# Key and query weights and the first context columns split inside the last two experts; LayerNorm applied on ScalarE; four tiles' rows loaded inside attention

## What was changed

The first 1,024 context columns, the query weights and the key bias are loaded in layer 0's experts, beside the key weights that already were. Six splits of 128x512 (`ahead`) are made there, four in expert 6 and two in expert 7, into tiles that the projection then uses. In the projection VectorE takes the LayerNorm statistics group by group, and ScalarE applies them (x times rstd plus shift) in place of VectorE; GpSimd makes the shift. `AHEAD` goes from 2 to 4.

```diff
@@ experts_layer0
+        def ahead(e, k):
+            if isinstance(e, int) and e == E - 2:
+                return k
+            return NG + k if last(e) and k < 2 else None
                 sp.dma_start(w_first[:], io["wK"]...)
+                sp.dma_start(lead_ctx[:], io["ctxT"][:, 0:2 * GT]...)
+                sp.dma_start(lead_wq[:], io["wQ"]).then_inc(keep["lead_in"], 16)
+                sp.dma_start(lead.bk[:], io["bK"]).then_inc(keep["lead_in"], 16)
 # ScalarE, after each unit's gelu and rounding
+                        i = ahead(e, unit // KF)
+                        if i is not None and unit % KF == 2:
...
+                            raw, hi, lo = lead.chunk(w_first, lead_wq, lead_ctx, i)
+                            a.activation(hi, raw, ACT.Copy).then_inc(lead.hi_done, 1)
 # VectorE, after each k's four rests and the weighing
+                        i = ahead(e, k)
+                        if i is not None:
+                            raw, hi, lo = lead.chunk(w_first, lead_wq, lead_ctx, i)
+                            v.wait_ge(lead.hi_done, i + 1)
+                            v.tensor_tensor(lo, raw, hi.bitcast(F32), ALU.subtract).then_inc(lead.lo_done, 1)
@@ project_layer1
 # GpSimd, per group k
-                ln.gpsimd(g)
-                g.wait_ge(wq_hi_done, 1)
-                g.tensor_tensor(wq_lo[:], wq, wq_hi[:].bitcast(F32), ALU.subtract).then_inc(wq_lo_done, 1)
+                for k in range(NG):
+                    cols = slice(GB * k, GB * k + GB)
+                    ln.gpsimd(g, k, k + 1)
+                    g.wait_ge(ln.rstd_done, k + 1)
+                    g.tensor_tensor(shift[:, cols], ln.mv[:, cols, 0], ln.rstd[:, cols], ALU.mult).then_inc(flipped, 1)
+                    g.wait_ge(flipped, k + 1)
+                    g.tensor_scalar(shift[:, cols], shift[:, cols], -1.0, None, ALU.mult).then_inc(shifted, 1)
 # TensorE
-                    if i == 0:
-                        t.wait_ge(wk_lo_done, 1)
-                    if i == NG:
-                        t.wait_ge(wq_lo_done, 1)
-                    t.wait_ge(lo_done, i + 1)
+                    if i >= 2:
+                        t.wait_ge(lo_done, i - 1)
 # ScalarE
-                a.wait_ge(wk_in, 16)
-                a.activation(wk_hi[:], wk, ACT.Copy).then_inc(wk_hi_done, 1)
-                round_group(0)
-                round_group(1)
-                a.wait_ge(w_in, 16 * 6)
-                a.activation(wq_hi[:], wq, ACT.Copy).then_inc(wq_hi_done, 1)
-                a.activation(bq8[:], bq[:], ACT.Copy, scale=float(DK) ** -0.5).then_inc(bq8_done, 1)
-                a.wait_ge(bq8_done, 1)
+                def normalise(k):
+                    a.wait_ge(shifted, k + 1)
+                    for n in range(GB * k, GB * k + GB):
+                        a.activation(ln.xn[:, n, :], x[:, n, :], ACT.Identity, bias=shift[:, n:n + 1],
+                                     scale=ln.rstd[:, n:n + 1]).then_inc(ln.xn_done, 1)
                 for i in range(2 * NG):
                     odd_units(i)
+                    if i < NG:
+                        normalise(i)
+                    if i == 0:
+                        a.wait_ge(w_in, 16 * 4)
+                        a.activation(bq8[:], bq[:], ACT.Copy, scale=float(DK) ** -0.5).then_inc(bq8_done, 1)
+                        a.wait_ge(bq8_done, 1)
                     if i == 1:
                         a.wait_ge(wv_in, 16)
                         a.activation(wv_hi[:], wv, ACT.Copy).then_inc(wv_hi_done, 1)
                     if i + 2 < 2 * NG:
                         round_group(i + 2)
 # VectorE
-                v.wait_ge(wk_hi_done, 1)
-                v.tensor_tensor(wk_lo[:], wk, wk_hi[:].bitcast(F32), ALU.subtract).then_inc(wk_lo_done, 1)
-                rest_group(0)
-                ln.statistics(v, x)
-                rest_group(1)
-                v.wait_ge(w_in, 16 * 6)
                 for i in range(2 * NG):
+                    if i < NG:
+                        ln.statistics(v, x, GB * i, GB * i + GB)
                     even_units(i)
-                    if i < NG:
-                        ln.normalise(v, x, i)
                     if i == 1:
+                        v.wait_ge(w_in, 16 * 4)
                         v.wait_ge(biased, 1)
                         v.tensor_tensor(bias_rows[:], bias_ps[:, 0:D], bo_rows[:], ALU.add).then_inc(bias_done, 1)
                     if i + 2 < 2 * NG:
                         rest_group(i + 2)
@@
-AHEAD = 2
+AHEAD = 4
```

More of the change, by code:

```diff
@@ L720, with __init__, high, chunk @@
 UNITS = NG * KF
+H1, DK = 16, 64
+HD = H1 * DK
+NC = HD // P
+HQ = 4
+NQ = H1 // HQ
+class Lead:
+    def __init__(self, nc, ctx):
+        def high(n, shape):
+            return ctx.enter_context(nc.sbuf_tensor(f"lead_{n}", shape, F32R, side="right"))
+        self.wk_hi, self.wk_lo = high("wk_hi", [P, HD]), high("wk_lo", [P, HD])
+        self.wq_hi, self.wq_lo = high("wq_hi", [P, HD]), high("wq_lo", [P, HD])
+        self.hi, self.lo = high("hi", [P, 2, GT]), high("lo", [P, 2, GT])
+        self.bk = ctx.enter_context(nc.sbuf_tensor("lead_bk", [P, NC], F32, side="right"))
+        self.hi_done, self.lo_done = nc.alloc_semaphore("lead_hi_done"), nc.alloc_semaphore("lead_lo_done")
+    def chunk(self, raw_wk, raw_wq, raw_ctx, i):
+        half = slice(FF * (i % 2), FF * (i % 2) + FF)
+        if i < 2:
+            return raw_wk[:, i, :], self.wk_hi[:, half], self.wk_lo[:, half]
+        if i < 4:
+            return raw_wq[:, half], self.wq_hi[:, half], self.wq_lo[:, half]
+        return raw_ctx[:, i - 4, :], self.hi[:, i - 4, :], self.lo[:, i - 4, :]
 def experts_layer0(nc, io, keep):
@@ L759, in experts_layer0 @@
         empty, empty_zero, empty_done = sb("b_empty", [P, ROW]), sem("b_empty_zero"), sem("b_empty_done")
+        lead, lead_ctx, lead_wq = keep["lead"], sb("b_lead_ctx", [P, 2, GT]), sb("b_lead_wq", [P, HD])
         emptied = sem("b_emptied")
@@ L803, in _ @@
                 sp.dma_start(w_first[:], io["wK"].rearrange("c (i f) -> c i f", i=2)).then_inc(keep["wk_in"], 16)
+                sp.dma_start(lead_ctx[:], io["ctxT"][:, 0:2 * GT].rearrange("c (k t) -> c k t", k=2)
+                             ).then_inc(keep["lead_in"], 16)
+                sp.dma_start(lead_wq[:], io["wQ"]).then_inc(keep["lead_in"], 16)
+                sp.dma_start(lead.bk[:], io["bK"]).then_inc(keep["lead_in"], 16)
                 def refill(e, b):
@@ L938, in body @@
                             gate.scalar_turned(a, tr_ps[:, 1, :])
+                        i = ahead(e, unit // KF)
+                        if i is not None and unit % KF == 2:
+                            if i == 0:
+                                a.wait_ge(keep["wk_in"], 16)
+                                a.wait_ge(keep["lead_in"], 48)
+                            raw, hi, lo = lead.chunk(w_first, lead_wq, lead_ctx, i)
+                            a.activation(hi, raw, ACT.Copy).then_inc(lead.hi_done, 1)
                     round_inner(e, UNITS - 1)
@@ L1032, in _ @@
                 add_to_x(3)
[L1035 to L1039, removed]
 def head(q, j):
@@ L1088, in project_layer1 @@
         spare = keep["payload"][:].rearrange("p i n c -> p (i n c)")
-        ctxT, wq = spare[:, 0:TOK], spare[:, TOK:TOK + HD]
+        ctxT = spare[:, 0:TOK]
         ctx_in = [sem(f"c_ctx_in{k}") for k in range(NG)]
@@ L1092, in project_layer1 @@
         ln.place_xn(nc, ctx)
[L1093 to L1097, removed]
+        wv = keep["w_first"][:].rearrange("p i f -> p (i f)")
+        lead = keep["lead"]
+        wk_hi, wk_lo, wq_hi, wq_lo = lead.wk_hi, lead.wk_lo, lead.wq_hi, lead.wq_lo
+        hi, lo = lead.hi, lead.lo
+        shift, shifted, flipped = sb("c_shift", [P, NB]), sem("c_shifted"), sem("c_flipped")
+        bq, bk, bv, bq8 = sb("c_bq", [P, NC]), lead.bk, sb("c_bv", [P, NC]), sb("c_bq8", [P, NC])
         bo_rows, bias_rows = sb("c_bo_rows", [P, D]), sb("c_bias_rows", [P, D])
-        hi, lo = sb("c_hi", [P, 2, GT], F32R), sb("c_lo", [P, 2, GT], F32R)
         tr_ps = ctx.enter_context(nc.psum_tensor("c_tr", [P, 2, GT], F32))
@@ L1104, in project_layer1 @@
         w_in, wv_in = sem("c_w_in"), sem("c_wv_in")
-        wk_hi_done, wk_lo_done = sem("c_wk_hi_done"), sem("c_wk_lo_done")
-        wq_hi_done, wq_lo_done = sem("c_wq_hi_done"), sem("c_wq_lo_done")
         wv_hi_done, wv_lo_done = sem("c_wv_hi_done"), sem("c_wv_lo_done")
@@ L1129, in load_ctx @@
                     sp.dma_start(ctxT[:, cols], io["ctxT"][:, cols]).then_inc(ctx_in[k], 16)
-                load_ctx(0)
-                load_ctx(1)
-                for dst, src in ((wq, "wQ"), (bq[:], "bQ"), (bk[:], "bK"), (bv[:], "bV")):
+                load_ctx(2)
+                for dst, src in ((bq[:], "bQ"), (bv[:], "bV")):
                     sp.dma_start(dst, io[src]).then_inc(w_in, 16)
@@ L1136, in _ @@
                 sp.dma_start(bo_rows[:], io["bO"].broadcast_to([P, D])).then_inc(w_in, 16)
-                load_ctx(2)
```

(15 more changed lines are left out.)

## The computation

```python
x = x + _L0_xattn_ref(_layernorm(x), ctx_1024, ctx_1024, ...)
x = x + _L0_ffn_ref(_layernorm(x), ...)          # 8 experts, all tokens: gelu(x W1 + b1) W2 + b2, weighed
x = x + _L1_xattn_ref(_layernorm(x), ctx_1024, ctx_1024, mask, ...)
x = x + _L1_ffn_ref(_layernorm(x), ...)          # 8 experts, two per token
# in _L1_xattn_ref, 16 heads of 64:
q = (Q @ wQ_w.T + wQ_b);  k = (K @ wK_w.T + wK_b);  v = (V @ wV_w.T + wV_b)
```

## Where the time went without the edit

| what | before |
|---|---|
| median of 3 runs (lowest to highest) | 782.64 us (779.48 to 785.55) |
| the profiled execution, time and span | 781.95 us, span 780.2 us |
| TensorE (PE) busy | 653.8 us (84%) |
| VectorE (DVE) busy | 534.2 us (68%) |
| ScalarE (ACT) busy | 476.7 us (61%) |
| GpSimd (POOL) busy | 331.5 us (42%) |

### One profiled run, no edit

One profiled execution on the slowest core, in us unless ns is written; L12 is line 12 of the kernel. 1 busy time (PEld: TensorE's weight loads), 2 busy tenths in 40 slices (PEclk: granted clock), 3 DMA queues, 4 the chain that ended last, 5 costly groups with the idle time before them and its releaser, 6 DMA issues. The chain is left out here.

```text
span 780.2 us, 15881 instructions
## 1 busy us (share of the span) xinstructions
PE 653.8 (84%) x5159; PEld 504.6 (65%) x5159; DVE 534.2 (68%) x1129; ACT 476.7 (61%) x1162; POOL 331.5 (42%) x323
## 2 busy tenths in 40 slices
PE   4487887579999999994997998888888699799990
PEld 2355666368788888883785777677767456466660
DVE  8777998875879888876765687777879443233332
ACT  3456676458778787872454888777677534244440
POOL 4367887850315133102221545476485414423332
PEclk9858999769999999997999999999899999899995
DMA  4697554113999983204000111130210111111105
GB/s 128 142 257 158 117 116 92 18 57 73 175 175 176 170 150 76 55 1 148 1 0 1 50 51 50 47 111 14 86 37 12 32 29 49 52 37 37 40 23 163
DMA packets 121740, 62.52 MB, mean 80 GB/s; under 512 B 66098, under 2 KB 110005, under 8 KB 121536
## 3 DMA queue, kind: packets, MB, share of 16 engines
q1 hardware_dynamic: 96000, 45.71, 25.2%
q10 hardware_dynamic: 23392, 11.60, 10.1%
q0 software_dynamic: 2272, 4.24, 1.6%
HBM read 41.11 MB, written 19.83 MB: 78 GB/s over the span
## 5 line engine op out<-in xcount | busy, mean ns | idle before, releaser
L976 DVE TENSOR_TENSOR b_in_lo<-b_inner,b_in_hi 128x512 fp32r<-128x512 f32 x128 | 100.9, 822 | 38.9 <-ACT b_in_hi L912 38.7
L924 ACT ACTIVATE b_inner<-b_up,b_b_now 128x512 f32<-128x512 f32 x128 | 87.4, 686 | 32.2 <-PE b_up L677 30.3
L1643 POOL TENSOR_TENSOR f_prob<-f_expd,f_rtotal 128x512 f32<-128x512 f32 x64 | 66.7, 1042 | 75.2 <-DVE f_rtotal L1854 72.7
L1786 ACT ACTIVATE f_expd<-f_s,f_negmax 128x128 f32<-128x128 f32 x256 | 90.6, 378 | 11.7 <-DVE f_negmax L1846 11.6
L557 POOL TENSOR_TENSOR a_prob<-a_expd,a_rtotal 128x1024 f32<-128x1024 f32 x32 | 76.1, 2377 | 31.8 <-DVE a_rtotal L489 21.6
L912 ACT ACTIVATE b_in_hi<-b_inner 128x512 fp32r<-128x512 f32 x128 | 79.8, 632 | 0.0
L2018 POOL DMA_INDIRECT expert_rows<-d_y,qk x39 | 38.0, 974 | 88.8 <-DVE d_y L2161 86.1
L2154 DVE TENSOR_TENSOR d_inner<-d_relu,d_u 128x512 f32<-128x512 f32 x39 | 26.8, 688 | 65.6 <-PE d_u L2046 63.2
L668 POOL TENSOR_TENSOR b_w_hi<-b_w,b_zeros 128x512 fp32r<-128x512 f32 x14 | 22.2, 1584 | 108.2 <-DMA b_w<-in_W_dram 67.5
L1694 PE MATMUL f_t<-ident,f_prob 128*128 128x128 f32 x256 | 41.4, 285 | 23.7 <-POOL f_prob L1643 22.9
L1786 ACT ACTIVATION_READ_ACCUMULATOR f_expd<-f_s,f_negmax 128x1 f32 x256 | 56.1, 219 | 0.0
(11 more groups left out here) (276 smaller groups left out, 1690.4 us busy)
## 6 DMA issues: line engine op xcount, KB each, us to landing
routed_rows<-b_empty ACTq DMA_DIRECT2D x1, 8385.0 KB, 91.9
b_gate_rows<-gate_rows SPq DMA_DIRECT2D x8, 1024.0 KB, 15.3
kn<-k_parts SPq DMA_DIRECT2D x16, 288.0 KB
qn<-q_parts SPq DMA_DIRECT2D x16, 288.0 KB
b_w<-in_W_dram SPq DMA_DIRECT2D x14, 256.0 KB, 17.3
qk<-routed_rows SPq DMA_DIRECT2D x39, 65.0 KB, 1.8
qk<-in_Wg_dram SPq DMA_DIRECT2D x8, 256.0 KB, 2.8
qk<-in_Wu_dram SPq DMA_DIRECT2D x8, 256.0 KB, 3.1
```

The source lines that it names most:

```text
L924: a.activation(inner[:, k % 2, c, :], up_ps[:, c, :], ACT.Gelu, bias=b1_now[:, b, c:c + 1]).then_inc(innered, 1)
L976: v.tensor_tensor(in_lo[:, k % 2, c, :], inner[:, k % 2, c, :], in_hi[:, k % 2, c, :].bitcast(F32), ALU.subtract).then_inc(in_lo_done, 1)
L1643: g.tensor_tensor(prob[:, q % 2, :, :], expd[:, q, :, :], rtotal[:, q, :].unsqueeze(2).broadcast_to([P, HQ, T]), ALU.mult).then_inc(probed, 1)
L1786: ins = a.activation(expd[:, q, j, :], s_ps[:, q, j, :], ACT.Exp, bias=negmax[:, q, j:j + 1], accum_out=total[:, q, j:j + 1])
```

## Expected

TensorE was taken to bound both stages. Gains of up to 9.9 us, less 6 us of stalls and 0.5 us for splits, left 3.4, called 4 for the slow clock: 778.6 us, range 772 to 784.

## Measured

Change in run time: -0.47%.

| what | before | after |
|---|---|---|
| median of 10 runs each (lowest to highest) | 782.43 us (779.48 to 785.55) | 778.52 us (775.96 to 785.01) |
| ratio to before, 95% interval | | 0.9953 (0.993 to 0.9975), 3.7 us less |
| the profiled execution, time and span | 781.95 us, span 780.2 us | 785.01 us, span 783.2 us |
| PE, DVE, ACT, POOL busy | 653.8, 534.2, 476.7, 331.5 us | 655.6, 529.1, 482.3, 329.9 us |
| layer 0's attention, to the experts' first pass | 159.5 us | 162.9 us |

The execution that was profiled after the change was the longest of its ten, and longer than the one profiled before. The table shows why two spans alone would mislead: layer 0's attention, where the instructions are the same, ahead of everything that was changed, took 3.5 us more (162.94 for 159.48 us), which is more than the whole span grew.

The account below looks back on a forecast made before the run.

Parts of the forecast that it names:

- fit into the experts, charged 0.5 us: Experts 6 and 7: six added roundings and rests fit into gaps of ScalarE and VectorE, at 0.5 us.
- The price feared, 7.9 us: Experts: added splits delay units one for one, 6 x (0.63 + 0.69) = 7.9 us, total 786 us; no separate chance given.
- 4.6 us go ahead of the first pass: Projection's start: of TensorE's 6.75 us idle, only the block's change, estimated at 2.2 us, remains; 4.6 us go.
- The wait for the last bias load goes, 2.50 us: Projection: TensorE's 2.50 us of idle at the last bias load disappears.
- the slow clock behind it may come back, 2.8 us: Projection, behind the bias wait: clock at 0.50 for six microseconds, some 2.8 us lost, which could be regained.
- Four stalls, about 6 us, less where the clock is low anyway: Projection, after each of the first four groups: TensorE stalls 2.4, 1.5, 1.5 and 0.5 us, about 6 us.
- The four normalisations had been taken as 1.1 us: Projection, chain from the end of group 0: four normalisations on ScalarE charged about 1.1 us of 5.2 us.
- A slow clock hides some of the stall, hence 4 us and not 3.4: Projection: a slow clock hides some of the stall, so the net gain of 3.4 us was raised to 4.
- Loading four tiles' rows inside attention in place of two (`AHEAD`) is worth nothing: Attention: AHEAD = 4 was charged nothing.

## Review

### Why the prediction was right in its mechanism, and where its terms were off

The measured outcome, 0.9953 of the time before, has one main cause: the change brings the projection's first pass (a matmul of 512 columns) forward by 4.6 us and takes a wait of 2.50 us and part of the time at 1.2 GHz away behind it, and then gives most of this back in four stalls of TensorE, 7.45 us together where 0.84 us stood before, because of the order in which it put the moved work. With ScalarE rounding before it normalises and VectorE taking statistics before it waits, and nothing else altered, the stalls were 0.21 us and the kernel took 771.87 us, 0.9902 of the kernel before beside it (0.9874 to 0.9931); the changed kernel was at 0.9953 of before and, in a second comparison, at 0.9979.

Point by point:

- *The early splits (six roundings on ScalarE and six subtractions on VectorE) fit into the experts, charged 0.5 us.* They do: TensorE is busy for all of a 36.00 us stretch with them as without. From the experts' first pass to their last transposition it was 194.9 us before and 195.3 us after; with the splits it lay between 194.1 and 195.7 us over six profiles, without them at 194.9 and 194.7, so their price is inside the scatter. The price feared, 7.9 us, had every added split delayed the experts one for one, did not come.
- *4.6 us go ahead of the first pass.* TensorE's idle time there fell from 6.75 to 2.13 us, by 4.62. Without the early splits and their loads, the rest of the change kept, it was 6.72 us, and the kernel took 786.25 us, 5.7 us more than before: the early splits and loads carry the whole gain.
- *The wait for the last bias load goes, 2.50 us, and the slow clock behind it may come back, 2.8 us.* The wait went. Of the clock only part came back. Before, 14 passes ran at 1.2 GHz behind that wait; after, some 8 do, behind the first stall, 0.2 us lost with each (0.43 us from pass to pass for 0.23): 1.6 us for 2.8, so 1.2 us came back.
- *Four stalls, about 6 us, less where the clock is low anyway.* This is the step with the mis-sized term. The stalls stood where they were put, at the ends of the first four groups of 512 tokens, and for the reason given: ScalarE normalises before it rounds, VectorE waits for that rounding, and behind the first three its statistics still come ahead of the eviction that frees a bank for TensorE. They were 2.78, 1.68, 2.01 and 0.98 us for 2.4, 1.5, 1.5 and 0.5. The four normalisations had been taken as 1.1 us, and they take 1.64 us; each stall came out 0.2 to 0.5 us longer. That a stall of 0.84 us stood in the stage before, behind a subtraction of VectorE that took 2.48 us in place of 0.69, and would go was left out of the sum. Moving the statistics out of the chain took 1.03 to 1.05 us off each of the first three stalls and nothing off the fourth; putting the normalisation back on VectorE left 1.85 us of stalls and 774.27 us.
- *A slow clock hides some of the stall, hence 4 us and not 3.4.* It did not: the slow stretch comes behind the first stall and adds to it, and that stall was 2.78 us with eight slow passes at the projection's start as with none.
- *Loading four tiles' rows inside attention in place of two (`AHEAD`) is worth nothing.* The changed kernel took 779.19 us with two and 778.59 us with four beside it, and in neither trace does TensorE wait for the third or fourth tile's rows.

So the net was 2.0 us in the stage of the first trace (64.8 to 62.8 us from the experts' last transposition to attention's first score) and 2.2 us in that of a second, less than the 4 us forecast; in the profile of the changed kernel with two tiles' rows, the one that started at the full clock, it was 3.5 us. The terms as measured give 4.62 + 2.50 + 0.84 + 1.2 - 7.45 = 1.7 us of the first trace's 2.0 us; the rest is not assigned. That the forecast of 778.6 us met the median of 778.52 us so closely is therefore in part chance, and in the second comparison the changed kernel was 0.9979 of before (0.995 to 1.0009), 1.6 us less, which does not exclude no change at all. Layer 0's attention, which the change does not touch, took from 158.4 to 162.9 us in eight profiles, as much as the whole effect. How far one chip differs from another for this change is left open.

The normalisation's size could have been had beforehand. By the Trainium skill, "ScalarE: Activation LUTs", section "What ACT_TABLE_LOAD costs", an activation takes 186 ns and 0.833 ns for each element of a row, about 93 ns more for each per-partition operand, and back-to-back ones overlap by about 93 ns. An estimate from that page for 128 elements with a scale and a bias of that kind is 479 ns, and 1.64 us for four. The trace agrees, with 483 ns and 1.64 us.

### What to carry to other kernels

When work is moved to an engine with time to spare, follow the chain from the end of one group to the first eviction of the next: what stands ahead of a producer that another engine waits for counts in full, even where the engine is busy for little more than half of the time, as ScalarE (52%) and VectorE (53%) were in this projection. Put whatever nobody waits for behind the producer on one engine and ahead of the wait on the other; here that order was worth 8.4 us in its stage (60.4 to 52.0 us from the projection's first pass to attention's first score), more than the change itself, which was worth 2.0 us there. Read such an effect in its own stage, since a stage that was not touched can scatter by as much as the total moves.

### What the runs showed of the hardware

- Four 128x128 activations with per-partition scale and bias took 1.64 us on ScalarE, one 128x512 rounding 0.63 us and four 128x128 normalisations on VectorE 1.11 us: the same elements at very different prices.
- TensorE's clock fell to 1.2 GHz in three of three profiles of the changed projection behind a stall of 2.78 us that followed 6 us or more of passes at the full clock, and it did so not at once but 0.6 to 1.3 us after the passes had resumed; behind the later stalls of 2.02 us and less in the same profiles it stayed at 2.4 GHz. With the early splits left out it fell behind a stall of 1.97 us too, 1.0 us after the passes had resumed. Behind a stall of 2.46 us in that run, and behind the wait of 2.50 us in the unchanged kernel, the very first pass ran at 1.2 GHz. So the length of a stall alone did not settle it here.
- Behind the same 2.13 us of idle at the block's start, the clock stood at 0.50 to 0.62 in the first 2 us of five profiles and at 1.00 in the sixth, which saved that one some 1.5 us. The Trainium skill, "TensorE: Matmul & The Clock Gate", Part 1, says that the number of slow matmuls at a kernel's start varies from run to run of one kernel. The traces agree at this block's start: three profiles of the same projection had 8, 8 and no slow passes, and three with its later work reordered had 7, 12 and 13.
